# A mixture-of-experts scatter that adds weighted rows into four sums per token, in place of a plain scatter of eight picked rows

### What does this kernel compute?

```python
logits = einsum('th,eh->te', x, gate_w)            # 1024 tokens x 64 experts
probs = softmax(logits)
topk_w, topk_idx = top_k(probs, 8)
combine = (one_hot(topk_idx, 64) * topk_w[..., None]).sum(axis=1)
for e in range(64):
    g = x @ w13[e][:128].T
    u = x @ w13[e][128:].T
    acc = acc + combine[:, e, None] * ((silu(g) * u) @ w2[e].T)
x = x + acc
```

### What was edited?

The product of the down projection is multiplied by its routing weight as ScalarE copies it out, and the scatter adds into sums_dram, at row token x 4 + chain, in place of writing. Padding rows are added too, into 512 rows of their own behind those of the tokens. sums_dram is filled with zeros at the start. The rows in slots_dram grow from 272 to 321 values: they carry the 64 weights and the token's number in place of eight keys and eight places. The last stage fetches 4 rows per token and adds them up.

```diff
-ROWW = D + 2 * TOPK
+ROWW = D + E + 1
-        picks_dram = nc.dram_tensor("picks_dram", (TOK * TOPK, D), F32).ap()
+        sums_dram = nc.dram_tensor("sums_dram", ((TOK + P) * CHAINS, D), F32).ap()
...
+            zeros = ZERO[:, 0:D].unsqueeze(1).to_broadcast([P, TOK * CHAINS // P, D])
+            sp.dma_start(sums_dram[0:TOK * CHAINS].rearrange("(r p) d -> p r d", p=P), zeros).then_inc(s_fill, 16)
...
-                sp.dma_start(G[:, T, :], picks_dram[T * P * TOPK:(T + 1) * P * TOPK, :].rearrange("(p k) d -> p (k d)", p=P)).then_inc(s_g[T], 16)
+                sp.dma_start(G[:, T, :], sums_dram[T * P * CHAINS:(T + 1) * P * CHAINS, :].rearrange("(p k) d -> p (k d)", p=P)).then_inc(s_g[T], 16)
...
-                pool.indirect_dma_start(out=picks_dram, out_offset=bass.IndirectOffsetOnAxis(ap=IS[:, i:i + 1].bitcast(U32), axis=0),
-                                        in_=OB[:, i, :], in_offset=None, bounds_check=TOK * TOPK - 1, oob_is_err=False).then_inc(s_add[i], 16)
+                pool.indirect_dma_start(out=sums_dram, out_offset=bass.IndirectOffsetOnAxis(ap=IS[:, i:i + 1].bitcast(U32), axis=0),
+                                        in_=OB[:, i, :], in_offset=None, compute_op=ALU.add).then_inc(s_add[i], 16)
...
-                act.activation(IS[:, i:i + 1], ID[:, i:i + 1], ACT.Copy, bias=float(SKIP))
-                act.activation(OB[:, i, :], ps[:, 4 + i % 2, 0:D], ACT.Copy).then_inc(s_ob[i], 1)
+                act.activation(IS[:, i:i + 1], ID[:, i:i + 1], ACT.Copy, bias=float(i))
+                act.activation(OB[:, i, :], ps[:, 4 + i % 2, 0:D], ACT.Copy, scale=WT[:, i:i + 1]).then_inc(s_ob[i], 1)
...
+                    dve.wait_ge(s_sf, T + 1)
+                    dve.tensor_tensor(RW[:, t, D:D + E], PB[:, t, :], SEL[:, t, :], ALU.mult)
...
-                dve.scalar_tensor_tensor(MATCH[:, i, :], XR[:, buffer, D:D + TOPK], key, XR[:, buffer, D + TOPK:ROWW], ALU.is_equal, ALU.mult,
-                                         accum_out=ID[:, i:i + 1]).then_inc(s_id[i], 1)
+                dve.tensor_copy(WT[:, i:i + 1], XR[:, buffer, weight])
+                dve.scalar_tensor_tensor(ID[:, i:i + 1], XR[:, buffer, D + E:D + E + 1], VAL[:, which, j], OFF[:, which, j],
+                                         ALU.mult, ALU.add).then_inc(s_id[i], 1)
+
+            def more_labels(i, before, buffer, j):
+                e = dve.value_load(EJ[0:1, 0, j], min_val=0, max_val=E - 1)
+                labels(i, before, buffer, 1, j, bass.ds(e + D, 1))
...
-                if t < NT * TOPK:
-                    if t >= 2:
-                        dve.wait_ge(s_pw, t - 1)
-                    weight_of(t // TOPK, t % TOPK)
...
-                for k in range(TOPK):
-                    n = T * (TOPK - 1) + k
-                    if k:
-                        dve.wait_ge(s_fold, n)
-                    made = dve.scalar_tensor_tensor(X3[:, T, :], G[:, T, k * D:(k + 1) * D], W8[:, T, k:k + 1], X3[:, T, :], ALU.mult, ALU.add)
-                    made.then_inc(s_fold if k + 1 < TOPK else s_fs, 1)
+                dve.tensor_tensor(G[:, T, 0:2 * D], G[:, T, 0:2 * D], G[:, T, 2 * D:4 * D], ALU.add).then_inc(s_fold, 1)
+                dve.wait_ge(s_fold, 2 * T + 1)
+                dve.tensor_tensor(G[:, T, 0:D], G[:, T, 0:D], G[:, T, D:2 * D], ALU.add).then_inc(s_fold, 1)
+                dve.wait_ge(s_fold, 2 * T + 2)
+                dve.tensor_tensor(X3[:, T, :], X3[:, T, :], G[:, T, 0:D], ALU.add).then_inc(s_fs, 1)
```

More of the change, by code:

```diff
@@ L42 @@
 RING = FIXED_SLOTS + EARLY_SLOTS + HEAD_SLOTS + LATE_SLOTS
-SKIP = 16384
 MORE = 24
@@ L163, in pool_order @@
     return in_order(early + out + steps("pool"))
-C_ID, C_TRI, C_IOTA, C_P, C_E8, C_QS, C_SLOT, C_KEY, C_PICK = 0, 128, 256, 384, 386, 387, 389, 453, 517
-C_W = 581
+C_ID, C_TRI, C_IOTA, C_P, C_E8, C_QS, C_SLOT, C_TOK, C_OFF = 0, 128, 256, 384, 386, 387, 389, 453, 461
+C_W = 462
 SLOPE0 = 2.0 ** (-2.0 ** (3 - H.bit_length() + 1))
@@ L199, in decoder_kernel @@
         NTF = sb("NTF", [P, 1])
-        VAL = sb("VAL", [P, MAXT])
-        KEY = sb("KEY", [P, MAXT])
+        VAL = sb("VAL", [P, 2, MAXT])
+        OFF = sb("OFF", [P, 2, MAXT])
         EJ = sb("EJ", [1, 2, MAXT], I32)
@@ L207, in decoder_kernel @@
         ID = sb("ID", [P, CHAINS])
-        MATCH = sb("MATCH", [P, CHAINS, TOPK])
         IS = sb("IS", [P, CHAINS], I32)
+        WT = sb("WT", [P, CHAINS])
         XRT = sb("XRT", [P, CHAINS, KD, P])
@@ L215, in decoder_kernel @@
         V8 = sb("V8", [P, NT, TOPK])
[L216 to L219, removed]
+        SV = sb("SV", [P, TB, E])
+        PB = sb("PB", [P, TB, E])
         WA = sb("WA", [P, FIXED_SLOTS, PART])
@@ L300, in decoder_kernel @@
         sb = placed(rest_at, rest_size)
-        G = sb("G", [P, NT, TOPK * D])
+        G = sb("G", [P, NT, CHAINS * D])
         ps = ctx.enter_context(nc.psum_tensor("ps", [P, 8, 512], F32))
@@ L343, in decoder_kernel @@
         s_g, s_fs, s_out = [sem(f"s_g{i}") for i in range(NT)], sem("s_fs"), sem("s_out")
-        s_pw = sem("s_pw")
+        s_off, s_ejx = sem("s_off"), sem("s_ejx")
         def produced(eng, p, name):
@@ L361, in ring @@
                 slot -= size
-        def own(t):
-            return C[:, C_KEY + t:C_KEY + t + 1] if t < E else KEY[:, t - E:t - E + 1]
         def loop_slot(i):
@@ L528, in to_slots @@
                     pool.wait_ge(s_ix, T + 1)
-                    pool.wait_ge(s_fill, 16)
+                    pool.wait_ge(s_fill, 32)
                 pool.indirect_dma_start(out=slots_dram, out_offset=bass.IndirectOffsetOnAxis(ap=IX[:, t, k:k + 1].bitcast(U32), axis=0),
@@ L800, in _ @@
             consumed(pe, B - 1, f"cum_{TB - 1}")
-            pe.matmul(ps[0:E, 6, 0:1], CNT[:, :], ONES[:, 0:1], start=True, stop=True).then_inc(s_cn, 1)
+            pe.matmul(ps[0:E, 6, 0:1], CNT[:, :], ONES[:, 0:1], start=True, stop=True)
+            pe.matmul(ps[:, 6, E:2 * E], ONES[:, :], CNT[:, :], start=True, stop=True).then_inc(s_cn, 1)
             def tiles_before():
@@ L916, in step @@
                     if ln == 2:
-                        dve.tensor_copy(RW[:, t, D + TOPK:ROWW], C[:, C_PICK + T * TOPK:C_PICK + (T + 1) * TOPK])
+                        dve.tensor_copy(RW[:, t, D + E:D + E + 1], C[:, C_TOK + T:C_TOK + T + 1])
                     normed = RW[:, t, 0:D] if ln == 2 else XN[:, ln, t, :]
@@ L995, in step @@
                     dve.wait_ge(s_re, T + 1)
-                    dve.tensor_scalar(PB[:, T, :], EL[:, t, :], RE[:, t:t + 1], None, ALU.mult).then_inc(s_pb, 1)
+                    dve.tensor_scalar(PB[:, t, :], EL[:, t, :], RE[:, t:t + 1], None, ALU.mult).then_inc(s_pb, 1)
                     dve.wait_ge(s_pb, T + 1)
-                    dve.max(M8[:, t, :], PB[:, T, :]).then_inc(s_m8, 1)
+                    dve.max(M8[:, t, :], PB[:, t, :]).then_inc(s_m8, 1)
                     dve.wait_ge(s_m8, T + 1)
-                    dve.match_replace(PX[:, t, :], M8[:, t, :], PB[:, T, :], -1.0).then_inc(s_px, 1)
+                    dve.match_replace(PX[:, t, :], M8[:, t, :], PB[:, t, :], -1.0).then_inc(s_px, 1)
                     dve.wait_ge(s_px, T + 1)
@@ L1009, in step @@
                     dve.tensor_tensor(CNT[:, :], CNT[:, :], SELB[:, t, :], ALU.add).then_inc(s_cnt, 1)
-                    dve.tensor_tensor(SV[:, T, :], ps[:, bank, 0:E], C[:, C_SLOT:C_SLOT + E], ALU.add).then_inc(used, 1)
+                    dve.tensor_tensor(SV[:, t, :], ps[:, bank, 0:E], C[:, C_SLOT:C_SLOT + E], ALU.add).then_inc(used, 1)
                     consumed(dve, p, f"cum_{t}")
                     dve.wait_ge(s_sf, T + 1)
-                    dve.tensor_tensor(SV[:, T, :], SV[:, T, :], SEL[:, t, :], ALU.mult).then_inc(s_sv, 1)
+                    dve.tensor_tensor(SV[:, t, :], SV[:, t, :], SEL[:, t, :], ALU.mult).then_inc(s_sv, 1)
                     dve.wait_ge(s_sv, T + 1)
-                    dve.max(V8[:, T, :], SV[:, T, :]).then_inc(s_v8, 1)
+                    dve.max(V8[:, T, :], SV[:, t, :]).then_inc(s_v8, 1)
                     dve.wait_ge(s_v8, T + 1)
@@ L1018, in step @@
                         dve.wait_ge(s_scat[T - TB], TOPK * 16)
-                    dve.tensor_copy(RW[:, t, D:D + TOPK], V8[:, T, :])
                     dve.tensor_scalar(IX[:, t, :], V8[:, T, :], -1.0, None, ALU.add).then_inc(s_ix, 1)
@@ L1049, in _, with valid @@
             dve.wait_ge(s_cn, 1)
+            def valid(which, counts, width):
+                dve.tensor_scalar(VAL[:, which, 0:width], counts, C[:, C_P + which:C_P + which + 1], None, ALU.is_gt).then_inc(s_val, 1)
+                dve.wait_ge(s_val, 2 * which + 1)
+                dve.tensor_scalar(OFF[:, which, 0:width], VAL[:, which, 0:width], -1.0, 1.0, ALU.mult, ALU.add).then_inc(s_val, 1)
+                dve.wait_ge(s_val, 2 * which + 2)
+                dve.tensor_scalar(OFF[:, which, 0:width], OFF[:, which, 0:width], C[:, C_OFF:C_OFF + 1], None, ALU.mult).then_inc(s_off, 1)
+            valid(0, ps[:, 6, E:2 * E], E)
```

(41 more changed lines are left out.)

### Where does the old version spend its time?

One profiled execution on the slowest core, in us unless ns is written; L12 is line 12 of the kernel. 1 busy time (PEld: TensorE's weight loads), 2 busy tenths in 40 slices (PEclk: granted clock), 3 DMA queues, 4 the chain that ended last, 5 costly groups with the idle time before them and its releaser, 6 DMA issues.

```text
span 476.7 us, 8004 instructions
## 1 busy us (share of the span) xinstructions
PE 334.7 (70%) x2295; PEld 264.6 (55%) x2295; DVE 276.1 (58%) x1213; ACT 170.7 (36%) x563; POOL 189.6 (40%) x230
## 2 busy tenths in 40 slices
PE   1656877887789688866720489999998999993000
PEld 0534455665466555535510368988887999972000
DVE  3294654778677757775560164555564554541897
ACT  0226466446644554431020032444343444432000
POOL 3280010111275027446547143565555656653000
PEclk9959589999999769977755597999999999997555
DMA  7999200000021402149913577999999754632960
GB/s 212 402 358 350 77 1 0 2 1 1 14 102 63 146 20 99 59 131 400 411 53 115 154 252 221 364 373 386 386 365 353 237 141 133 181 128 86 428 259 33
DMA packets 47946, 89.35 MB, mean 187 GB/s; under 512 B 7303, under 2 KB 30362, under 8 KB 46880
## 3 DMA queue, kind: packets, MB, share of 16 engines
q1 hardware_dynamic: 40416, 71.52, 43.8%
q0 software_dynamic: 7488, 17.33, 9.9%
HBM read 61.55 MB, written 30.93 MB: 194 GB/s over the span
## 4 chain that ended last, share of the span: by engine, by line
PE 42%; DVE 19%; DMA 11%; issue 11%; POOL 9%; ACT 7%; SPq 0%; POOLq 0%; ACTq 0%; DVEq 0%
PE ps L833 13%; DMA picks_dram<-OB,IS 7%; PE ps L843 7%; DVE X L1150 7%; PE ps L735 5%; POOL slots_dram L530 5%; PE ps L766 4%; ACT PR L590 3%; PE ps L819 3%; DVE ps L1034 3%; PE ps L712 3%; PE ps L758 2%; PE ps L741 2%; DMA slots_dram<-RW,IX 2%; POOL RSTD L501 2%
## 5 line engine op out<-in xcount | busy, mean ns | idle before, releaser
L548 POOL DMA_INDIRECT picks_dram<-OB,IS x92 | 90.7, 986 | 80.2 <-ACT OB L647 54.1
L530 POOL DMA_INDIRECT slots_dram<-RW,IX x64 | 63.2, 988 | 25.4 <-issue 18.1
L590 ACT ACTIVATE PR<-ps,MN 128x128 f32<-128x128 f32 (+1 forms) x128 | 46.4, 423 | 62.0 <-DVE MN L1034 61.9
L1112 DVE TENSOR_TENSOR HT<-ps,SG 128x128 f32<-128x128 f32 x92 | 26.7, 290 | 68.3 <-ACT SG L639 68.3
L766 PE MATMUL ps<-C,PR 128*128 128x128 f32 x192 | 38.6, 318 | 28.9 <-ACT PR L590 28.4
L735 PE MATMUL ps<-CS,XS 128*128 128x512 f32 x192 | 54.1, 421 | 6.7 <-issue 6.5
L499 POOL TENSOR_SCALAR VE<-MV 128x1 f32<-128x1 f32 x24 | 5.8, 243 | 131.3 <-DVE MV L907 131.2
L1095 DVE COPY XRT<-ps 128x256 f32<-128x256 f32 x92 | 38.7, 420 | 27.0 <-PE ps L819 26.5
L819 PE MATMUL ps<-C,XR 128*128 128x128 f32 x184 | 36.2, 282 | 21.1 <-DMA XR<-slots_dram 20.6
L1034 DVE CUSTOM_DVE_ANT_0 ps<-ps,NB 128x128 f32<-128x128 f32 (+1 forms) x128 | 42.4, 381 | 11.5 <-PE ps L758 11.5
L766 PEld LDWEIGHTS ps<-C,PR 128*128 128x128 f32 x192 | 23.6, 157 | 44.0 <-ACT PR L590 42.9
(11 more groups left out here) (146 smaller groups left out, 580.1 us busy)
## 6 DMA issues: line engine op xcount, KB each, us to landing
WB<-in_w_all SPq DMA_DIRECT2D x45, 384.0 KB, 5.6
XR<-slots_dram SPq DMA_DIRECT2D x92, 136.0 KB, 3.9
WA<-in_w_all SPq DMA_DIRECT2D x27, 384.0 KB, 5.3
slots_dram<-ZERO SPq DMA_DIRECT2D x1, 8704.0 KB, 36.5
G<-picks_dram SPq DMA_DIRECT2D x8, 1024.0 KB, 11.8
WE<-in_w_all SPq DMA_DIRECT2D x12, 384.0 KB, 4.7
WL<-in_w_all SPq DMA_DIRECT2D x8, 384.0 KB, 10.6
picks_dram<-OB,IS POOLq DMA_INDIRECT x92
```

What stands on the lines that cost most here:

```text
L530: pool.indirect_dma_start(out=slots_dram, out_offset=bass.IndirectOffsetOnAxis(ap=IX[:, t, k:k + 1].bitcast(U32), axis=0), in_=RW[:, t, :] ...
L548: pool.indirect_dma_start(out=picks_dram, out_offset=bass.IndirectOffsetOnAxis(ap=IS[:, i:i + 1].bitcast(U32), axis=0), in_=OB[:, i, :], i ...
L590: act.activation(PR[:, n % 2, lo:hi], ps[:, n % GO, lo:hi], ACT.Exp, bias=MN[:, n % 4, c:c + 1], scale=-1.0).then_inc(s_ex, 1)
```

### How long did it take before?

| what | value |
|---|---|
| time, median of 3 | 478.19 us |
| the profiled execution, its time / its span | 478.56 us / 476.7 us |
| TensorE, VectorE, ScalarE, GpSimd busy | 70%, 58%, 36%, 40% of the span |
| the scatters of line 548: count, busy of GpSimd, one | 92, 90.7 us, 986 ns |
| first and last of them start at | 276.1 us and 435.0 us |
| moved by DMA | 89.35 MB, mean 187 GB/s |
| DMA share and rate from 440 to 450 us | 1.01, 426 GB/s |
| granted TensorE clock from 300 to 425 us | 1.00 |

### Did it help?

The edit cost 1.1% of the run time.

| | before | after |
|---|---|---|
| time, median | 477.78 us (4 runs) | 482.84 us (4 runs) |
| ratio to before, 95% interval | | 1.0111 (1.0057 to 1.0164) |
| the profiled execution, its time / its span | 478.56 / 476.7 us | 483.31 / 481.4 us |
| first scatter of the expert loop starts | 276.15 us | 273.67 us |
| 57th scatter starts | 377.49 us | 392.16 us |

The three differences make up the span's 4.7 us: the loop starts 2.5 us earlier, takes 27.0 us longer, and the tail is 19.9 us shorter.

What follows compares the result with a forecast made beforehand. Each chain's wait for its last scatter was taken as the path under the weight loads, then VectorE's 64 steps in the tail. 478 - 23 (tail) + 39 (loop) = 494 us, range 457 to 530.

Steps and rivals of the forecast that it cites:

- The tail: After the last scatter: eight fetches carry 4 MB instead of 8, ending some 16 us after 437.21 instead of 39.5, 23 less.
- The working given for the 1.4: In the tail: three additions per tile estimated at 1.4 us, from 1,024 elements against the 256 that take 484 ns.
- each chain's wait for its last scatter: Expert loop under weight loads: the next copy into a chain's buffer waits for its scatter, 5.45 of each 6.80 us round.
- 3 us more per scatter under load: Expert loop under weight loads: adds read destinations first, making rounds 9.8 us instead of 6.8; 13 rounds cost 39 us.
- the 3.9 us of a separate load of rows: Reads of slots_dram take 3.9 us; from this the forecast estimated 3 us more per scatter under load.
- the rounds behind the weight loads pay nothing: Later expert loop: with 2 us more landing, rounds of about 5.5 us stay below TensorE's 6.4, so no cost.
- TensorE's 6.4 us per four tiles: Later expert loop: the TensorE time that a scatter's round of about 5.5 us was forecast to stay below.
- Wider rows, the larger fill and the small VectorE steps: Other parts of the change: wider rows, the 4 MB fill and added small VectorE steps were taken as costing nothing.
- padding rows are now added too: Expert loop scatters: an add reads its destination for all 128 rows of a tile, part of the 3 us more per scatter.

### Why the direction was right and the size was not

The change made the kernel 1.1% slower, 482.84 us against 477.78 (ratio 1.0057 to 1.0164). The main cause is the add in the scatter: with it taken out, and all other parts of the change left in, the kernel took 454.4 us. Most of that difference is GpSimd's own time. Its scatter instruction takes 1558 ns with the add and 959 ns as a plain write, and a plain write with a fill ahead of it that made GpSimd's period 1.85 us, like the add's 1.86 us, took 474.9 us. As ratios to the kernel before, run beside each of them, the three stand at 0.9567 (plain write), 0.9948 (with the fill) and 1.0111 (the change): GpSimd's time is 0.038 of 0.054, 18 us of 26. What is left is 8 us. By my estimate from the intervals each of the two parts is good to some 3 us. The 8 us go with what the adds do to the DMA engines and to the landing; how they divide between these two was not shown, nor whether the wider rows have a share in them.

Point by point:

- The tail was forecast 23 us shorter and came out 19.9 us shorter. The mechanism is the one named: half the bytes, three additions in place of eight weighted steps. From the start of the fetch to the end of the span it took 18.0 us, where 16 were forecast and 39.5 stood before. The additions take 1.52 us per block and not 1.4. The working given for the 1.4, 1,024 elements against 256 that take 484 ns, comes to 1.9 us. Run back to back from 467.04 us, 8 x 1.52 = 12.2 us, they set the end. The landing of the last scatter, 3.75 us instead of 2.11, came on top of the 18.0.
- The forecast took each chain's wait for its last scatter as the path all through the weight loads. That was right for the kernel after, and only in parts for the kernel before. There TensorE was already busy 67.6 of the 70 us from 300 to 370, and from 327 to 346 us the path is its own matmuls, one group behind the other:

```profile
327.47 0.70 PE ps L843 x2
328.39 0.89 PE ps L833 x8
329.94 0.89 PE ps L833 x8
```

- The term that was mis-sized is "3 us more per scatter under load", times 13 rounds: 39 us. Of one round on the path in each kernel, the scatter took 7.95 us instead of 5.45, but the rest of the round took 0.94 us instead of 1.35. Over the 11 rounds from the 13th to the 57th scatter the mean round went from 6.76 to 8.49 us: 1.7 us more each and 19.0 in all. The three rounds ahead of these became 1.8 us shorter. So up to the 57th scatter the loop lost 17.2 us (118.5 us against 101.3), not 39. With a plain write the mean of the 11 rounds was 6.72 us, and with the plain write and a fill of GpSimd's missing time 7.75: here too 1.0 of the 1.7 us is GpSimd's time, which the forecast did not have. The forecast had its 3 us from the 3.9 us of a separate load of rows.
- The step that failed outright is that the rounds behind the weight loads pay nothing. It compared the round trip of a scatter with TensorE's 6.4 us per four tiles and left out that GpSimd's instruction would get longer. Four scatters of 1.86 us make 7.4 us, so from the 57th to the last scatter the loop took 67.4 us instead of 57.5, a loss of 9.9 us. With the plain write and the fill of the same period this part took 66.6 us, and with the plain write alone 58.7: here GpSimd's time is nearly all of it.
- Wider rows, the larger fill and the small VectorE steps were taken as nothing. With them and a plain write the loop took 158.4 us against 158.9 before: right as long as the add is not there. That padding rows are now added too was given as part of the price; with them skipped again the loop took 187.4 us against 185.9, so no cost of theirs is seen.
- In sum, -23 + 39 = +16 us was forecast and +5 measured: the tail gave 3 us less than forecast, the loop lost 12 us less, and it started 2.5 us earlier, which no term had. That start lay anywhere from 270.7 to 273.7 us in the changed kernel and its variants, so part of it is chance. The loop's 27 us are themselves 22 us less than forecast under the loads and 10 us more behind them. That these two errors have opposite signs is luck: with the part under the loads at its 17 us and the rest still at nothing, the sum would have been -23 + 17, a faster kernel.

The queue figures say how an add differs from a write of the same rows: 12,975 packets for 11.8 MB against 4,398 for 12.1 MB, and 81 us of the DMA engines' time in the loop against 30. From 320 to 350 us the engines moved 325 GB/s at a share of 1.11 with the adds and 405 GB/s at 1.04 with the plain writes. The Trainium skill, page "Collectives: The Full Stack", section "The bandwidth ceiling: the fold count and why AG ≠ RS ≠ AR", says of a ring's ReduceScatter that it is slower than an AllGather because its add needs two source reads, with two read descriptors per chunk. The trace, of another kind of transfer, agrees in direction: the engines' time is 2.7 times that of the write. The Trainium skill, page "DMA: Bandwidth & Descriptors", section "SWDGE vs HWDGE vs iDMA", says that for a DMA issued from GpSimd that engine computes the descriptors itself before anything moves. The 959 ns that became 1558 ns, and that stayed at 1558 when 29% of the bytes were skipped, agree with a cost that goes by the rows listed and not by the bytes moved.

Giving each chain two buffers took ScalarE's wait for landings from 68.9 us to 1.0, yet the kernel went only from 1.0111 to 1.0069 of the time before, with intervals that overlap. Two limits stood behind the wait: GpSimd's 91 x 1.86 = 169 us for the loop, and the DMA engines, at a share of 1.11 while the weights come in. TensorE then waited 14.4 us for its rows, whose loads landed after 12.7 us instead of 7.8. How much each of the two limits takes of that kernel was not shown.

### What carries over to other kernels?

When work is moved into a DMA, price three things on their own: the engine that issues it, the DMA engines' time, and the landing. Compare the issuing engine's new time per tile with the tile period of the engine that sets the pace; here 1.29 us of GpSimd per tile fitted under TensorE's 1.6 us, and 1.86 us did not. A long wait in the list of waits is worth only the distance to the next limit, so look that one up before the wait is taken away.

### What did the runs show of the hardware?

- An indirect scatter of 128 rows of 1 KB occupied GpSimd for 959 ns as a write, 984 ns as a write with a bounds check, and 1558 ns with the add in float32, with the bounds check or without; the next one began 0.30 us later when they stood back to back.
- The last scatter, with no loads beside it and the scatter ahead of it issued 1.3 to 1.9 us earlier, landed after 2.11 us (a checked write), 2.43 us (a plain write) and 3.75 us (an add); the last add with padding skipped landed after 2.73 us.
- Rows that the bounds check skips save DMA time (a share of 33.2% against 43.3%) but no GpSimd time and hardly a packet (12,960 against 12,975).
- A fill of 128 x 560 values took GpSimd 0.59 us and one of 128 x 730 took 0.72 us.
